# All loads of the head packed into one DRAM tensor, each of them contiguous

### Which function is being tuned?

```python
# attention: 16 query heads, 4 key/value heads of 32; window of 128 keys and 16 meta tokens
q = (x @ Wq + bq);  kv = (x @ Wkv + bkv)          # x: (2, 2048, 512), layer norm applied
q, k = apply_rope(q, pos), apply_rope(k, pos)
attn = softmax(where(allowed, q k^T / sqrt(32), -inf))
x = x + layernorm((attn v) @ Wo + bo)
# experts: 8 of width 128, top 2, and a shared one
h = gelu(einsum('td,ebd->teb', x, wd) + bd) * combine
x = x + layernorm(einsum('teb,edb->td', h, wu) + combine @ bu + shared)
```

### What was edited?

Everything that SyncE loads at the head, but for the output bias, becomes a piece of one flat DRAM tensor `early`, packed by the host in the order of the loads. Key, value and query weights, cosine tables and masks, which were slices of larger tensors, get pieces of their own. The 23 loads, their order and what they write stay.

```diff
+EARLY = [("x_halo", (P, E)), ("x0", (P, E)), ("ident", (P, P)), ("x_meta", (META, E)), ("w_k", (P, KC, P)), ("x1", (P, E)), ("b_col", (P, 2, PARTS)),
+         ("cs0_0", (P, 2, K_COLS[0].stop - K_COLS[0].start)), ("w_q0", (P, KC, P)), ("w_q1", (P, KC, P)), ("mask_0", (P, WINDOW)),
+         ("cs0_1", (P, 2, K_COLS[1].stop - K_COLS[1].start)), ("w_q2", (P, KC, P)), ("w_q3", (P, KC, P)), ("w_v", (P, KC, P)), ("xb", (P, 2, E)),
+         ("mask_1", (P, TILES - 1, WINDOW)), ("cs1", (P, 2, GROUPS[1].stop - GROUPS[1].start)), ("wo", (P, REP, E)), ("gate", (P, KC, EXPERTS)),
+         ("lower", (P, EXPERTS, EXPERTS)), ("b_down", (BOT, UNITS))]
+EARLY_SHAPE = dict(EARLY)
+
+
+def piece_of(early, name):
+
+    at = 0
+    for n, shape in EARLY:
+        size = int(np.prod(shape))
+        if n == name:
+            break
+        at += size
+    flat = early[at:at + size].rearrange("(p n) -> p n", p=shape[0])
+    return flat if len(shape) == 2 else flat.rearrange("p (a b) -> p a b", a=shape[1])
...
-            sp.dma_start(x_all[:, 0, :], ins["x_rows"][0]).then_inc(ld_halo, 16)
...
-            sp.dma_start(w_raw[:, K_PART, :, :], ins["w_kv"][:, K_PART]).then_inc(ld_w[K_PART], 16)
...
-            sp.dma_start(cs[0][:, :, K_COLS[0]], ins["cs0"][:, :, K_COLS[0]]).then_inc(ld_cs0[0], 16)
-            sp.dma_start(w_raw[:, Q_PART, :, :], ins["w_q"][:, 0]).then_inc(ld_w[Q_PART], 16)
...
-            sp.dma_start(mask_sb[:, 0, :], ins["masks"][:, 0, :]).then_inc(ld_mask[0], 16)
...
-            sp.dma_start(x_all[:, 3:5, :], ins["x_rows"][3:5].rearrange("t p e -> p t e")).then_inc(ld_xb, 16)
...
+            def load(piece, tile, landed):
+                sp.dma_start(tile, piece_of(ins["early"], piece)).then_inc(landed, 16)
+
+            load("x_halo", x_all[:, 0, :], ld_halo)
...
+            load("w_k", w_raw[:, K_PART, :, :], ld_w[K_PART])
...
+            load("cs0_0", cs[0][:, :, K_COLS[0]], ld_cs0[0])
+            load("w_q0", w_raw[:, Q_PART, :, :], ld_w[Q_PART])
...
+            load("mask_0", mask_sb[:, 0, :], ld_mask[0])
...
+            load("xb", x_all[:, 3:5, :], ld_xb)
...
+        early = np.concatenate([pieces[n].reshape(-1) for n, _ in EARLY])
```

More of the change, by code:

```diff
@@ L324, in _ @@
         def _(sp):
-            sp.dma_start(x_all[:, 0, :], ins["x_rows"][0]).then_inc(ld_halo, 16)
-            sp.dma_start(x_all[:, 1, :], ins["x_rows"][1]).then_inc(ld_x0, 16)
-            sp.dma_start(ident[:, :], ins["ident"]).then_inc(ld_eye, 16)
-            sp.dma_start(x_meta[:, :], ins["x_meta"]).then_inc(ld_meta, 16)
-            sp.dma_start(w_raw[:, K_PART, :, :], ins["w_kv"][:, K_PART]).then_inc(ld_w[K_PART], 16)
-            sp.dma_start(x_all[:, 2, :], ins["x_rows"][2]).then_inc(ld_x1, 16)
@@ L331, in _ @@
-            sp.dma_start(b_col[:, :, :], ins["b_col"]).then_inc(ld_bcol, 16)
-            sp.dma_start(cs[0][:, :, K_COLS[0]], ins["cs0"][:, :, K_COLS[0]]).then_inc(ld_cs0[0], 16)
-            sp.dma_start(w_raw[:, Q_PART, :, :], ins["w_q"][:, 0]).then_inc(ld_w[Q_PART], 16)
-            sp.dma_start(w_raw[:, Q_PART + 1, :, :], ins["w_q"][:, 1]).then_inc(ld_w[Q_PART + 1], 16)
-            sp.dma_start(mask_sb[:, 0, :], ins["masks"][:, 0, :]).then_inc(ld_mask[0], 16)
-            sp.dma_start(cs[0][:, :, K_COLS[1]], ins["cs0"][:, :, K_COLS[1]]).then_inc(ld_cs0[1], 16)
@@ L337, in _ @@
-            sp.dma_start(w_raw[:, Q_PART + 2, :, :], ins["w_q"][:, 2]).then_inc(ld_w[Q_PART + 2], 16)
-            sp.dma_start(w_raw[:, Q_PART + 3, :, :], ins["w_q"][:, 3]).then_inc(ld_w[Q_PART + 3], 16)
-            sp.dma_start(w_raw[:, V_PART, :, :], ins["w_kv"][:, V_PART]).then_inc(ld_w[V_PART], 16)
-            sp.dma_start(x_all[:, 3:5, :], ins["x_rows"][3:5].rearrange("t p e -> p t e")).then_inc(ld_xb, 16)
-            sp.dma_start(mask_sb[:, 1:TILES, :], ins["masks"][:, 1:TILES, :]).then_inc(ld_mask[1], 16)
@@ L342, in _ @@
-            sp.dma_start(cs[1][:, :, :], ins["cs1"]).then_inc(ld_cs1, 16)
-            sp.dma_start(wo_raw[:, :, :], ins["wo"]).then_inc(ld_wo, 16)
+            def load(piece, tile, landed):
+                sp.dma_start(tile, piece_of(ins["early"], piece)).then_inc(landed, 16)
+            load("x_halo", x_all[:, 0, :], ld_halo)
+            load("x0", x_all[:, 1, :], ld_x0)
+            load("ident", ident[:, :], ld_eye)
+            load("x_meta", x_meta[:, :], ld_meta)
+            load("w_k", w_raw[:, K_PART, :, :], ld_w[K_PART])
@@ new lines, in _ @@
+            load("x1", x_all[:, 2, :], ld_x1)
+            load("b_col", b_col[:, :, :], ld_bcol)
+            load("cs0_0", cs[0][:, :, K_COLS[0]], ld_cs0[0])
+            load("w_q0", w_raw[:, Q_PART, :, :], ld_w[Q_PART])
+            load("w_q1", w_raw[:, Q_PART + 1, :, :], ld_w[Q_PART + 1])
+            load("mask_0", mask_sb[:, 0, :], ld_mask[0])
+            load("cs0_1", cs[0][:, :, K_COLS[1]], ld_cs0[1])
+            load("w_q2", w_raw[:, Q_PART + 2, :, :], ld_w[Q_PART + 2])
+            load("w_q3", w_raw[:, Q_PART + 3, :, :], ld_w[Q_PART + 3])
@@ L344, in _ @@
+            load("w_v", w_raw[:, V_PART, :, :], ld_w[V_PART])
+            load("xb", x_all[:, 3:5, :], ld_xb)
+            load("mask_1", mask_sb[:, 1:TILES, :], ld_mask[1])
+            load("cs1", cs[1][:, :, :], ld_cs1)
+            load("wo", wo_raw[:, :, :], ld_wo)
             sp.dma_start(b_out[:, :], ins["L0_attn_bo"].partition_broadcast(P)).then_inc(ld_bo, 16)
-            sp.dma_start(gate_raw[:, :, :], ins["gate"]).then_inc(ld_gate, 16)
-            sp.dma_start(lower[:, :, :], ins["lower"]).then_inc(ld_small, 16)
@@ L347, in _ @@
-            sp.dma_start(b_down[:, :], ins["b_down"]).then_inc(ld_small, 16)
+            load("gate", gate_raw[:, :, :], ld_gate)
+            load("lower", lower[:, :, :], ld_small)
+            load("b_down", b_down[:, :], ld_small)
             wait_full(sp, ("vT", 1))
@@ L1404, in core_constants @@
         masks[b % 2 * HALF:(b % 2 + 1) * HALF, b // 2] = np.where(allowed, f(0), f(-BIG))
-    return {"masks": masks, **{f"cs{n}": np.ascontiguousarray(tables[:, :, cols]) for n, cols in enumerate(GROUPS)}}
+    return {"mask_0": masks[:, 0], "mask_1": masks[:, 1:], "cs0_0": tables[:, :, K_COLS[0]], "cs0_1": tables[:, :, K_COLS[1]], "cs1": tables[:, :, GROUPS[1]]}
 _AS_THEY_ARE = ["L0_attn_bo"]
@@ L1417, in shared_arrays @@
     wq = a["L0_attn_Wq"].reshape(KC, P, KV, REP, HD).transpose(1, 3, 0, 2, 4).reshape(P, REP, KC, P)
-    arrays["w_kv"] = a["L0_attn_Wkv"].reshape(KC, P, 2, P).transpose(1, 2, 0, 3)
-    arrays["w_q"] = wq
+    w_kv = a["L0_attn_Wkv"].reshape(KC, P, 2, P).transpose(1, 2, 0, 3)
+    arrays["w_k"], arrays["w_v"] = w_kv[:, 0], w_kv[:, 1]
+    for n in range(REP):
+        arrays[f"w_q{n}"] = wq[:, n]
     bq = a["L0_attn_bq"].reshape(KV, REP, HD).transpose(1, 0, 2).reshape(REP, P)
@@ L1446 @@
         halo = x[b, first - P:first] if first else np.zeros((P, E), x.dtype)
-        sets = {"x_rows": np.stack([halo, *x[b, first:first + OWN].reshape(TILES, P, E)]), "x_meta": x[b, :META]}
-        in_maps.append({**{n: np.ascontiguousarray(v) for n, v in sets.items()}, **shared, **core_constants(first)})
+        own = x[b, first:first + OWN].reshape(TILES, P, E)
+        pieces = {"x_halo": halo, "x0": own[0], "x1": own[1], "xb": own[2:].transpose(1, 0, 2), "x_meta": x[b, :META], **shared, **core_constants(first)}
+        early = np.concatenate([pieces[n].reshape(-1) for n, _ in EARLY])
+        in_maps.append({"early": early, **{n: v for n, v in shared.items() if n not in EARLY_SHAPE}})
     nc = bacc.Bacc("TRN2", target_bir_lowering=False, num_devices=1)
```

### What did one profiled run look like?

How to read it: one execution, slowest core, us unless ns; L and a number is a source line. 1 busy time by engine, 2 the same in 40 slices (tenths; PEclk the granted TensorE clock), 3 DMA queues, 4 the chain that set the end, 5 groups by cost and what they waited for, 6 DMA issues and landing times.

```text
span 156.1 us, 3194 instructions; the slowest of 8 cores (154.9 to 156.1 us)
## 1 busy us (share of the span) xinstructions
PE 142.8 (91%) x1146; PEld 115.4 (74%) x1146; DVE 105.3 (67%) x335; ACT 88.9 (57%) x237; POOL 66.7 (43%) x75
## 2 busy tenths in 40 slices
PE   6997968988999999998999999799999999999960
PEld 5775857866787767875667779799988888887840
DVE  1777499896764896569889579628854313458593
ACT  3066466789990777866898362025775336454141
POOL 0355498824665654800173175400663031551151
PEclk9999999999999999999999999999999999999997
DMA  4899993000000000079981000240000000000033
GB/s 133 126 256 201 275 304 117 0 6 0 4 0 0 0 0 8 0 246 264 312 337 61 0 4 0 67 134 6 0 0 0 0 0 0 0 4 0 0 133 135
DMA packets 4895, 12.24 MB, mean 78 GB/s; under 512 B 1024, under 2 KB 2048, under 8 KB 4496
## 3 DMA queue, kind: packets, MB, share of 16 engines
q1 hardware_dynamic: 4736, 11.51, 25.8%
q0 software_dynamic: 144, 0.52, 1.2%
HBM read 10.99 MB, written 1.05 MB: 77 GB/s over the span
## 4 chain that ended last, share of the span: by engine, by line
PE 64%; DVE 8%; POOL 7%; DMA 6%; SPq 5%; ACT 4%; issue 3%; POOLq 1%; DVEq 0%; ACTq 0%
PE t_bank L608 10%; PE s_bank L584 9%; DMA w_raw<-w_q 6%; PE s_bank L445 5%; PE y_bank L483 5%; PE t_bank L584 5%; PE t_bank L454 4%; PE t_bank L458 3%; ACT probs L730 3%; PE y_bank L608 3%; PE y_bank L493 3%; PE y_bank L496 2%; PE t_bank L396 2%; PE s_bank L566 2%; PE t_bank L402 2%
## 5 line engine op out<-in xcount | busy, mean ns | idle before, releaser
L730 ACT ACTIVATE probs<-s_bank,neg_max 128x208 f32<-128x208 f32 x64 | 27.4, 440 | 13.9 <-DVE neg_max L1118 10.3
L1118 DVE CUSTOM_DVE_ANT_0 s_bank<-s_bank,mask_sb 128x208 f32<-128x208 f32 x64 | 22.0, 405 | 4.8 <-PE s_bank L445 4.8
L1007 POOL TENSOR_TENSOR wu_lo<-wu_raw,wu_hi 128x512 fp32r<-128x512 f32 x8 | 10.4, 1294 | 26.2 <-ACT wu_hi L681 17.2
L445 PE MATMUL s_bank<-kT,qT 32*64 32x208 f32 x256 | 12.3, 359 | 3.2 <-POOL qT L928 1.9
L730 ACT ACTIVATION_READ_ACCUMULATOR probs<-s_bank,neg_max 128x1 f32 x64 | 13.5, 211 | 0.0
L1320 DVE TENSOR_TENSOR h_sb<-g_sb,s_bank 128x512 f32<-128x512 f32 x8 | 5.4, 684 | 9.4 <-PE s_bank L601 9.4
L584 PE MATMUL s_bank<-x2T_hi,wd_hi 128*128 128x256 f32 (+1 forms) x36 | 11.7, 326 | 0.0
L584 PE MATMUL s_bank<-x2T_lo,wd_hi 128*128 128x256 f32 (+1 forms) x36 | 11.5, 319 | 0.0
L584 PE MATMUL s_bank<-x2T_hi,wd_lo 128*128 128x256 f32 (+1 forms) x36 | 11.5, 318 | 0.0
L445 PEld LDWEIGHTS s_bank<-kT,qT 32*64 32x64 f32 x256 | 4.9, 129 | 8.2 <-issue 2.9
L1109 DVE COPY pT_rest<-t_bank 80x512 f32<-80x512 f32 x16 | 10.7, 671 | 0.3 <-PE t_bank L458 0.3
(11 more groups left out here) (202 smaller groups left out, 403.4 us busy)
## 6 DMA issues: line engine op xcount, KB each, us to landing
wd_raw<-wd SPq DMA_DIRECT2D x1, 2304.0 KB, 11.6
wu_raw<-wu SPq DMA_DIRECT2D x1, 2304.0 KB, 18.2
w_raw<-w_q SPq DMA_DIRECT2D x4, 256.0 KB, 8.3
wo_raw_sb<-wo SPq DMA_DIRECT2D x1, 1024.0 KB, 11.4
x_all<-x_rows SPq DMA_DIRECT2D x3, 256.0 KB, 3.5
out_rows<-x_all SPq DMA_DIRECT2D x3, 256.0 KB, 2.1
cs_sb<-cs SPq DMA_DIRECT2D x2, 272.0 KB, 8.7
w_raw<-w_kv SPq DMA_DIRECT2D x2, 256.0 KB, 7.8
```

The lines of the kernel that those rows point to most:

```text
L445: last = nc.tensor.matmul(s_bank[g][h * HALF:(h + 1) * HALF, 0:WINDOW], qT[head, r, group, at:at + HALF], kT[head, WINDOW_AT[b]:WINDOW_AT[ ...
L730: nc.scalar.activation(probs[:, c % 2, g, :], s_bank[g][:, 0:WINDOW], ACT.Exp, bias=neg_max[:, c % 2, g:g + 1], scale=-1.0, accum_out=row_ ...
L1007: nc.gpsimd.tensor_tensor(wu_lo[:, e % BUFS, :], wu_raw[:, e, :], wu_hi[:, e % BUFS, :].bitcast(F32), ALU.subtract).then_inc(wu_lo_ready, 1)
L1118: nc.vector.tensor_tensor_reduce(out=s_bank[g][:, 0:WINDOW], in0=s_bank[g][:, 0:WINDOW], in1=mask_sb[:, c // REP, :], scale=-SCALE, scalar ...
```

### What were the times without the change?

| what | before |
|---|---|
| time, median of 3 runs | 158.34 us (157.82 to 159.12) |
| the profiled execution: its own time | 157.88 us |
| its span, slowest core (all: 154.9 to 156.1) | 156.1 us |
| TensorE matmul busy | 142.8 us (91%) |
| VectorE / ScalarE / GpSimd busy | 105.3 / 88.9 / 66.7 us |
| granted TensorE clock, by core | 0.992 to 1.000 |
| main DMA queue (q1) | 4736 packets, 11.51 MB |

### Faster or slower?

The kernel needs nearly the same time, 0.46% less.

| | before | after |
|---|---|---|
| time, median of 20 runs each | 158.84 us (157.67 to 160.28) | 157.61 us (157.34 to 158.97) |
| runs of the 20 above 158.2 us | 15 | 2 |
| the profiled execution: its own time | 157.88 us | 158.97 us |
| its span, slowest core (all) | 156.1 us (154.9 to 156.1) | 157.2 us (154.6 to 157.2) |

The ratio is 0.9954, 95% interval 0.9934 to 0.9974: faster by 0.46%, about 0.73 us of 158.84. The two medians of the table lie further apart, 1.23 us; the ratio is taken as the measure here. Executions more than 1.5% above the fastest of their kernel, or with one die slowed, are left out of the ratios and of the counts of runs in the experiments. The lowest run fell by 0.33 us only; what went is the upper part of the spread.

The account below looks back on a forecast made before the run. In the first 30 us the kernel was taken to wait for weights as much as for engines, through SyncE's queue and the third query weight. Landing about 1.0 us earlier, 158.34 - 1.0 gives 157.3 us, range 155.6 to 159.2 us.

Parts of the forecast that it names:

- Reading without strides moves more bytes per second: Early loads: 1.84 MB read end to end at 291 instead of 251 GB/s take 6.3 instead of 7.3 us.
- The stretches named: Slices from 7.9 to 14.0 us, mostly strided, 251 GB/s; 17.5 to 25.4 us, mostly without gaps, 291 GB/s.
- the 1.84 MB of the forecast: Key and query weights, cosine tables and first mask, before the fourth query weight is in, now read end to end.
- The landing of the third and fourth query weights lies on the path, and time saved there moves the end one for one: Head: ScalarE idles 2.94 us before splitting third query weight; time saved there moves the end, up to about 2.9 us.
- The sum, 1.0 us off 158.34: Query weight landing about 1.0 us earlier, taken off 158.34 us, gives 157.3 us.
- the range: The predicted range of the time, 155.6 to 159.2 us.
- the change stays within 1%: Time within 1% of before, chance 0.46; faster by over 1% 0.35, slower by over 1% 0.19.
- The slow stretch near 5 us comes from the packets of the bias columns: Between 4.4 and 6.1 us, 80 and 33 GB/s, put down to small bias column packets, which the change leaves alone.
- The other side, slower reading from one tensor: One memory stretch for all transfers: 251 falls to 200 GB/s, 1.9 us longer, 160.2 us; over 1% slower 0.19.

### Why the time fell, and where the prediction was right and wrong

The main cause: the change moves the median core little (155.45 us before and 155.1 us after in the two profiles); it keeps the slowest core from falling behind. When an early transfer lands late in one of the eight cores, TensorE of that core waits for it between 10 and 15 us, its granted clock can then fall to 0.50 for about 3 us, and that core, which sets the time, ends late. In the changed kernel's profile this is core 0: the second own tile of x landed 7.6 us after its issue (median of the cores 5.8), the core's first key product came 0.9 us late, and the half clock behind it cost 1.2 us more. In the seven cores whose dip stands in a profile, it cost 0.9 to 1.4 us.

How often it happens is what changed. Of the 20 runs, 15 were above 158.2 us before and 2 after. Only one of the 20 runs before has its cores listed. On the two chips of the experiments, 16 of 46 runs of that kernel were above 158.2 us, and in 14 of these the slowest core had a mean clock of 0.988 or less; the two such runs after have one of 0.983 and one of 0.984. That the clock is a cause and not only a mark is shown twice. With the second own tile of x issued three places later in every core, the five cores that lost their clock took 143.9 to 144.1 us from the first key product on and the three that kept it 143.0. And with the loads left exactly as they were and six dummy products added to keep TensorE busy there, none of 12 runs had a core at 0.986 or less, against 12 of the 46, and the time fell by the same share, ratio 0.9962 (0.9934 to 0.9991) against 0.9954 (0.9934 to 0.9974) for the change.

Not all of the gain is this. On the two chips of the experiments the runs of the kernel before at or under 158.2 us had medians of 157.6 and 157.8 us, and the kernels with only the key weight, only the query weights or all pieces in contiguous tensors of their own, or with the dummy products, 157.2 to 157.4 us: on these chips that difference is over half of the fall of the median. On the chip of the change such runs fell from 157.82 (5 runs) to 157.61 us (18 runs), about 0.2 us. Part of it can lie in every core: with the key weight alone, or all pieces, contiguous in tensors of their own, the median core ended 0.2 us sooner than before. Why the dummy products, which speed no load, shorten those runs too was not found.

- *Reading without strides moves more bytes per second* (forecast 291 for 251 GB/s). The direction held and the size was short: 10 to 15 us went from a median of 218 to 309 GB/s. Both rates were read off the wrong slices: 251 is the average of 7.0 to 13.1 us, and 291 that of 15.8 to 23.6 us. The stretches named, 7.9 to 14.0 and 17.5 to 25.4 us, average 249 and 269 GB/s, and with these the 1.84 MB of the forecast take 0.55 us less, in place of 1.0. That the stride is what slows the reading fell: the same strided slices, packed into one tensor, moved 267 to 300 GB/s. Contiguous pieces without the one tensor gave the gain too, ratio 0.9961 (0.9930 to 0.9992). What in the placement sets the rate was not found.
- *The landing of the third and fourth query weights lies on the path, and time saved there moves the end one for one.* This is the step that failed. The path was read rightly: the chain ran through one of these two weights in seven cores of eight before, and in one after. Its price was not: the weights landed 1.8 and 2.2 us sooner (medians), but from the first key product to the end the median core took only 0.3 us less (143.0 instead of 143.3 us), and the slowest core of the profile before, where the third weight landed latest of all, lost 0.7 us there (143.7). Other work stood right behind the wait: in a core compared before and after, ScalarE's wait for the weight was followed by a new one of 2.21 us for TensorE, and the 0.66 us which that core gained there all came from the earlier key product. With the key weight alone made contiguous, and the transfers from 10 to 15 us about as slow as before (166 to 284 GB/s), the time already fell: ratio 0.9945 (0.9915 to 0.9975).
- *The sum, 1.0 us off 158.34.* It lies between the 0.73 us of the ratio and the 1.23 us between the medians, and the 157.61 us lie in the range, but that is luck: it priced a shift of every core, where the gain is mostly in how often one core falls behind. That the change stays within 1% was rightly the likeliest case.
- *The slow stretch near 5 us comes from the packets of the bias columns.* Not tested. The stretch stays, as forecast: between 4.4 and 5.3 us the cores moved 5 to 80 GB/s before the change and 7 to 89 after.
- *The other side, slower reading from one tensor.* It did not happen: the rate rose.

What could have been seen ahead: the times of the kernel before ran from 157.82 to 159.12 us, and its profile was of an execution of 157.88 us. Over a microsecond of spread stood beside a profile of the shortest of the three, in which every core's mean clock was 0.992 or more, so the median held something that the page did not show.

The Trainium skill, page "TensorE: Matmul & The Clock Gate", section "HAM oscillation — how this bites in real kernels", describes waits for DMA that send TensorE back to its lower clock, so that the next work starts cold. The trace agrees: in the slowest core of the changed kernel's profile, TensorE waits for a load from 12 to 13 us without a matmul, and from 15 us on its granted clock falls to 0.50. The kernel before has dummy products at the head already; by the counts above they covered the usual landing and not always a late one.

### What carries over to other kernels?

With eight cores the time is a maximum: read the spread of the times and the spans and clocks of all cores over several runs, and ask which core is last and why, before summing the chain of one profiled core. Where matmuls wait on the first loads, price a late landing twice, once as a wait and once as a half-speed stretch behind it; with the second own tile of x issued three places later, the second was worth about 1.1 us. A few dummy products in slots that are idle anyway can be worth as much as a faster load, here 0.4%. And a wait on the chain is worth only what the next wait behind it leaves over: here loads 2 us sooner brought 0.3 us.

### What did the runs show of the hardware that was not expected?

From 10 to 15 us, when the query weights are loaded as 2 KB pieces at an 8 KB pitch, a core moved 192 to 231 GB/s with them in a tensor of their own and 267 to 300 GB/s with the same pieces in the middle of a packed one. The chips of the two may differ, but on the chip of the packed one the kernel with only the key weight made contiguous moved 166 to 284. With only the query weights made contiguous, the key weight ahead of them, itself still strided, landed after 5.6 us (4.6 to 6.6 by core), where it took 6.4 us (5.8 to 6.6) in the profile of the kernel before; whether the query weights or the chip did that is open.

The Trainium skill, page "DMA: Bandwidth & Descriptors", section "Latency and other measured facts", reports rates that drop at large power-of-two row pitches and come back with padding or a contiguous layout. The pitches it measured are far larger than the 8 KB here, and the packed run shows that pitch alone did not set the rate; no run here tried a padded pitch.

What brings the half clock on is not settled either. With the second own tile of x issued later, a core waited 1.76 us for it without a matmul and kept its clock, and another, after 2.09 us, lost it; with the strided slices packed into one tensor a core lost it after waits of 0.63 and 0.90 us.
